# Two routed layers on eight cores: rows not chosen are normed twice and written once, and 20 instead of 24 halves of the output projection run in the last head pair

## The chip, the cores and the metric

The kernel runs on 8 cores of one Trainium2 chip, in two dies of four. Each core computes one of eight sequences by the same program. The metric is the time on the device, in microseconds, of the slowest core. Spans and rows are those of core 6, the slowest in the profiled execution.

## The reference

x is 8 x 2048 x 1024 in float32, one sequence a core. LN is a layer norm over the 1024 columns without gain or bias (eps 1e-5).

```
layer 0:  x = LN(x + attention(x))          16 heads of 64, causal, ALiBi slopes
          score = x . w_router ; top 1024 of the 2048 rows
          chosen rows: x += sigmoid(score) * (gelu(x W1 + b1) W2 + b2)
          x = LN(x)
layer 1:  x = LN(x + Wo (sigmoid(r) * wkv(k, v)))   time mixing with the row before
          score = x . w_r + b_r ; chosen: score above the 1024th largest
          chosen rows: x = gelu(x W1 + b1) W2 + b2  (added to x by the block that keeps it)
          x = LN(x)
```

In both layers the rows that are not chosen only pass through the second LN.

## The kernel before

A row tile is 128 rows; there are 16 of them (NT). A half is 128 rows by 512 columns, so the output projection has 32 halves, each eight matmuls of 128x512.

The program goes through five stages, and each engine has its own list for all of them: attention, first row tail, feed-forward of layer 0, mix, second row tail with the feed-forward of layer 1.

**Attention** (attn_tensor, attn_scalar, attn_vector) has 8 head pairs of 40 steps. WO_AT puts the first IN_LOOP = 24 halves of the output projection into the last 30 steps of the last head pair, all in bank 6. `at_step` says at which step after a half its row work runs: VectorE adds the half to the row tile (row_add, line 648), takes the moments, the product with the router's weights (row_dot, line 656) and the score, and compares scores.

**Ranks.** Row tile i is compared with all tiles before it (row_compare). TensorE turns the scores into a row and counts (exchange, with one slot each in EXCHANGES); VectorE reads the turned scores to R (line 695), compares the tile with itself (lines 707 and 709) and with the earlier ones (line 717). rank_a closes the first 12 tiles, one_hot and slot_mm turn ranks into ids of rows, slot_ids stores them, and gather_slots lets GpSimd fetch 4 x 128 chosen rows by indirect DMA as bf16 (XG, line 1212). turn_rows and turned transpose them into XTA. The last four tiles, rank_b and the second gather follow while TensorE already runs the first 32 groups of the up projection.

**Rows.** GpSimd (layer 0, lines 613 and 614) or ScalarE (layer 1) norms a tile in place and appends its score in four more columns; SyncE stores it to X1 or X3 (store_rows, line 999) and loads the next tile into one of five buffers XS (load_rows, line 992).

**Feed-forward.** ffn_tensor runs the up projection of slots 0 to 511 and then 512 to 1023 (line 1074, W1 in eight tiles W), and the down projection in 16 halves of 32 matmuls (line 1090) into four banks; ScalarE applies GELU (line 1134). ffn_vector has two parts in a row. First a pass over all 16 row tiles: SyncE loads a tile of X1 or X3 to XD, VectorE multiplies it by the factor of its second norm (line 1161), in layer 0 makes a bf16 copy, and SyncE stores both (ffn_sync, lines 1305 to 1314). Then for each 128 chosen rows the row tile XE, fetched again by GpSimd (line 1252) into one of three buffers, gets the two halves added (line 1189), is normed, and is scattered over what the pass has stored:

```
    for t in range(NT):
        x = k.XD[t % 2]
        e.wait_ge(s.xd0_in if t % 2 == 0 else s.xd1_in, 16 * (8 * l + t // 2 + 1))
        ...
        e.tensor_scalar(x, x, k.FT[:, t:t + 1], None, ALU.mult).then_inc(s.xd_f, 1)
    ...
    for j in range(8):
        ...
        for h in range(2):
            e.wait_ge(s.d_mm, 2 * n + h + 1)
            e.scalar_tensor_tensor(x[:, h * 512:h * 512 + 512], P[4 + 2 * (j % 2) + h], w if l == 0 else 1.0,
```

GpSimd's scatters wait for all of the pass's stores. FT comes from plain_variance on VectorE and two ScalarE operations (lines 1125 and 1127) ahead of the first GELU.

**Mix.** SyncE transposes X2B into XTM (line 1583), eight pieces for each of four blocks, and between the first and second block loads the router's weights of layer 1 (WRB, line 1590). VectorE sums them first of all (router_sum, line 931), then sets OM, which ScalarE's products PV (line 1468) wait for. GpSimd carries the last column of a block over (line 1535).

**Start.** SyncE asks for EV, BSP, CP, CB, IDENT, BOB, WRB and then two tiles of x (PR) for the bias pass; GpSimd's queue brings the weights and x transposed (XB).

## Time and profile before

| | us |
|---|---|
| runs | 1657.86, 1658.15, 1652.71 (median 1657.86) |
| the profiled execution | 1660.49 |
| its span, core 6 | 1658.9 |
| spans of cores 0 to 7 | 1650.5, 1657.8, 1643.4, 1651.9, 1658.1, 1646.6, 1658.9, 1648.4 |
| TensorE, VectorE, ScalarE, GpSimd busy | 1237.9, 744.6, 775.0, 264.5 |
| mean granted clock, cores 0 to 7 | 0.891, 0.890, 0.892, 0.890, 0.892, 0.892, 0.893, 0.892 |

The profiled execution's own time is 1.6 us more than the span of its slowest core. A busy share is a mean over five stages with different limits, so the table says little of what a change in one stage is worth. Times of rows are microseconds from the start of the span; a duration in the groups view is a mean over what the group holds. Where an engine waits, the row names the work that ended the wait.

### The profile page before, as it was taken

How to read it: one execution, taken by the hardware profiler on the slowest of the kernel's cores; microseconds unless marked ns; L12 is line 12 of the kernel's file. 1: busy time of each engine (PE TensorE's matmuls, PEld its weight loads, DVE VectorE, ACT ScalarE, POOL GpSimd, SP SyncE). 2: the span in 40 equal slices, each digit the busy share in tenths (PEclk: the TensorE clock that was granted, in tenths of full speed). 3: DMA queues.
4: the chain of work that ended last, by engine and by line, in shares of the span. 5: the costliest groups of instructions: out<-in, count | busy, mean ns of one | idle time of the engine just before them, and what ended most of it. 6: DMA issues, size and time to landing. Idle time of an engine off the chain costs nothing.

```text
span 1658.9 us, 20820 instructions; the slowest of 8 cores (1643.4 to 1658.9 us)
## 1 busy us (share of the span) xinstructions
PE 1237.9 (75%) x5917; PEld 504.5 (30%) x6033; DVE 744.6 (45%) x1575; ACT 775.0 (47%) x1264; POOL 264.5 (16%) x255
## 2 busy tenths in 40 slices
PE   2999899888878648997069527776777559992695
PEld 0333333223222224443024202332333234441242
DVE  0344543443346665201221149999999743101211
ACT  2678888787755313330022137666665343310221
POOL 4012110200001121100011113333233111000110
PEclk9999999999979878999579868898998879996798
DMA  9433330810045459598657532002114684896420
GB/s 174 69 89 90 90 90 1 153 52 1 25 103 126 104 90 172 122 179 211 199 164 133 135 70 63 13 14 65 51 57 120 142 126 104 152 205 181 146 66 38
DMA packets 64180, 173.49 MB, mean 105 GB/s; under 512 B 22341, under 2 KB 26949, under 8 KB 59080
## 3 DMA queue, kind: packets, MB, share of 16 engines
q0 software_dynamic: 20160, 77.63, 27.0%
q1 hardware_dynamic: 43912, 94.54, 19.3%
q8 instruction: 54, 0.88, 0.2%
q14 instruction: 54, 0.44, 0.1%
HBM read 169.98 MB, written 56.69 MB: 137 GB/s over the span
## 4 chain that ended last, share of the span: by engine, by line
PE 38%; DMA 21%; DVE 20%; issue 12%; ACT 4%; SPq 2%; POOL 1%; DVEq 1%; ACTq 0%; POOLq 0%
DMA X<-XD 8%; DMA y<-XD 7%; PE CX L367 6%; PE CX L1090 5%; PE P L1090 5%; PE SL L1074 5%; PE P L327 4%; PE SL L343 4%; DVE XL L1402 3%; PE P L320 3%; DVE AB L1424 2%; DVE AB L1414 2%; DMA XB<-xT 2%; DVE CXS L865 2%; DVE EK L1423 2%
## 5 line engine op out<-in xcount | busy, mean ns | idle before, releaser
L327 PE MATMUL P<-XB,WQK 128*128 128x512 bf16 x496 | 145.2, 390 | 29.5 <-DMA XB<-xT 28.8
L560 ACT ACTIVATE PB<-SL,BSP 128x512 bf16<-128x512 f32 (+1 forms) x240 | 133.1, 619 | 60.0 <-PE SL L343 58.7
L563 ACT ACTIVATE PB<-SL 128x1024 bf16<-128x1024 f32 x140 | 138.6, 1013 | 34.2 <-PE SL L343 32.5
L1134 ACT ACTIVATE H<-SL,CP 128x512 bf16<-128x512 f32 x128 | 87.3, 687 | 139.0 <-PE SL L1074 134.4
L1161 DVE TENSOR_SCALAR XD<-XD,STATS 128x1024 f32<-128x1024 f32 x32 | 24.0, 752 | 243.1 <-DMA XD<-X 243.1
L343 PE MATMUL SL<-QK 64*128 64x512 bf16 (+3 forms) x640 | 116.7, 361 | 12.2 <-ACT PB L563 7.8
L1074 PE MATMUL SL<-XTA,W 128*128 128x512 bf16 x496 | 117.1, 386 | 8.7 <-ACT H L1134 4.9
L1468 ACT ACTIVATE PV<-XTM,OM 128x512 f32<-128x512 bf16 x96 | 64.7, 720 | 104.7 <-DVE XL L1402 64.7
L1074 PE MATMUL SL<-XTB,W 128*128 128x512 bf16 x500 | 110.0, 379 | 2.9 <-DVE XTB L840 2.3
L1143 ACT ACTIVATE JA<-XE 128x1024 bf16<-128x1024 f32 x16 | 16.9, 1056 | 201.4 <-DVE XE L1189 201.4
L1360 PE MATMUL SL<-XL,KTA 128*128 128x512 bf16 x204 | 59.6, 427 | 57.0 <-DVE XL L1402 42.3
L858 DVE CAST QK<-P 128x512 bf16<-128x512 f32 x64 | 44.1, 689 | 124.3 <-PE P L327 121.9
L367 PE MATMUL CX<-PB,VTHI 128*128 128x512 bf16 (+3 forms) x310 | 86.7, 360 | 16.6 <-DVE CXS L865 12.8
L367 PE MATMUL CX<-PB,VTLO 128*128 128x512 bf16 (+3 forms) x315 | 85.3, 351 | 13.2 <-DVE CXS L865 9.5
L1086 PE MATMUL CX<-B2HL,CB 2*128 2x512 bf16 x16 | 6.5, 407 | 112.9 <-DVE XE L1189 110.1
L1090 PE MATMUL CX<-W,H 128*128 128x512 bf16 x378 | 86.6, 384 | 0.3
L1090 PE MATMUL P<-W,H 128*128 128x512 bf16 x379 | 85.1, 379 | 0.2
L343 PEld LDWEIGHTS SL<-QK 64*128 64x128 bf16 x640 | 31.6, 93 | 148.2 <-issue 147.6
L872 DVE TENSOR_TENSOR CTX<-CXS,REC 64x512 bf16<-64x512 f32 x64 | 51.3, 801 | 53.1 <-ACT REC L546 52.1
L327 PEld LDWEIGHTS P<-XB,WQK 128*128 128x128 bf16 x512 | 50.0, 100 | 81.5 <-issue 38.2
L1402 DVE SCALAR_TENSOR_TENSOR XL<-XTM,CP,PV 128x512 bf16<-128x512 bf16 x96 | 69.3, 781 | 9.4 <-ACT PV L1468 9.4
L320 PE MATMUL P<-WV,XB 128*128 128x512 bf16 x247 | 68.1, 383 | 1.8 <-DMA WV<-Wvh 1.2
(204 smaller groups left out, 2070.4 us busy)
## 6 DMA issues: line engine op xcount, KB each, us to landing
X<-XS SPq DMA_DIRECT2D x32, 514.0 KB, 6.0
W<-W1g POOLq DMA_DIRECT2D x16, 1024.0 KB, 19.2
XS<-X SPq DMA_DIRECT2D x32, 512.0 KB, 5.1
XD<-X SPq DMA_DIRECT2D x32, 512.0 KB, 4.5
W<-W2g POOLq DMA_DIRECT2D x12, 1024.0 KB, 17.4
PR<-x SPq DMA_DIRECT2D x16, 512.0 KB, 3.8
X<-PR SPq DMA_DIRECT2D x16, 512.0 KB, 5.0
X<-XD SPq DMA_DIRECT2D x16, 512.0 KB, 5.4
```

What stands on the lines that cost most here:

```text
L320: mm = e.matmul(out, k.XB[c][:, a * 128:(a + 1) * 128], k.WV[b][:, c * 512:(c + 1) * 512], start=(c == 0), stop=(c == NC - 1))
L327: mm = e.matmul(out, k.WQK[:, w0:w0 + 128], k.XB[c][:, b * 512:b * 512 + 512], start=(c == 0), stop=(c == NC - 1))
L343: mm = e.matmul(sl[:, i * 512 + lo:(i + 1) * 512], k.KT[hp % 2][64 * i:64 * i + 64, kt * 128:(kt + 1) * 128], k.QT[hp % 2][64 * i:64 * i + ...
L367: mm = e.matmul(P[4 + i][:, lo:512], k.VT[hp // 4][:, v0:v0 + 128], k.PB[n % 4][:, i * 512 + lo:(i + 1) * 512], start=(kt == 0), stop=(kt ...
L560: ac = e.activation(pb[:, i * 512 + lo:(i + 1) * 512], sl[:, i * 512 + lo:(i + 1) * 512], AF.Exp, scale=0.125, bias=k.BSP[:, b:b + 1])
L563: ac = e.activation(pb, sl, AF.Exp, scale=0.125)
L1074: mm = e.matmul(P[i % 4], w[:, q + c * 128:q + c * 128 + 128], k.XTS[l][b][:, c * 512:c * 512 + 512], start=(c == 0), stop=(c == NC - 1))
L1090: mm = e.matmul(P[4 + 2 * (j % 2) + h], k.HB[j // 4][:, hc * 512 + (j % 4) * 128:hc * 512 + (j % 4) * 128 + 128], w[:, (hc % 4) * 1024 + h ...
L1134: e.activation(k.HB[b][:, hc * 512:hc * 512 + 512], P[i % 4], act, bias=k.CP[:, b1 + hc:b1 + hc + 1], scale=1.0).then_inc(s.h_done, 1)
L1360: mm = e.matmul(P[pj % 5], w[pi][:, c * 1024 + kc * 128:c * 1024 + kc * 128 + 128], k.XL[blk % 2][pi][:, kc * 512:kc * 512 + 512], start=( ...
L1402: e.scalar_tensor_tensor(xl[j][:, cols], k.XTM[:, c, 16:528], k.CP[:, 72 + 8 * j + c:73 + 8 * j + c], k.PV[j], ALU.mult, ALU.add).then_inc ...
L1468: e.activation(k.PV[j], k.XTM[:, c, 15:527], AF.Identity, scale=k.OM[:, 8 * j + c:8 * j + c + 1]).then_inc(s.lp_a, 1)
```

## The change

- **Rows.** The factor of the second norm is known from the variance of the first, so row tiles are normed twice at once (R2, N2 hold both factors and shifts). In layer 0 they go to X2 and, by a DMA of GpSimd's queue that casts, to X2B; in layer 1 they go to the output. The pass over XD, plain_variance and the XD and XDB tiles are gone.
- **Chosen rows.** They are gathered once, in float32, into eight tiles XE that stay. The ratio between once and twice normed is made by row_root (ScalarE) and slot_values (GpSimd, as three bf16 parts together with the score), travels with the ids through slot_mm (eight columns where there were two), and scale_slots and ScalarE make the bf16 tiles XG from XE. Before the down projection VectorE multiplies the eight XE by the ratio in place.
- **Order.** IN_LOOP is 20. The 12 halves behind the loop, their exchanges and VectorE's work on them stand in a new order written out by hand. TensorE's exchanges in the loop come one step later.
- **Comparison.** Line 707's comparison with the tile itself is part of the wide one.
- **Waits and places.** The four W1 loads behind the first gather wait for its last row tile. SyncE's IDENT and what follows wait for the last block of x. The router sum of layer 1 is taken in unit 4 of the mix. Layer 1 has seven XS buffers. XS is reloaded in layer 0 when both the store and the copy to X2B have landed.

```diff
-IN_LOOP = 24
+IN_LOOP = 20
 WO_AT = {k: (H // 2 - 1) * STEPS + 10 + math.ceil(k * 29 / IN_LOOP) for k in range(IN_LOOP)}
...
 def attn_tensor(e, k):
...
-        for kk in at_step(n, 2, 1):
+        for kk in at_step(n, 3, 1):
             if kk > 5:
...
 def slot_mm(e, k, l, b, j):
...
+    if j == 0 or j == 12:
+        e.wait_ge(s.val_set, 2 * l + (j == 12) + 1)
     e.wait_ge(s.oh_done, o + 1)
     for q in range(4):
-        mm = e.matmul(k.SLOT[b][:, 2 * q:2 * q + 2], k.OH[o % 2][:, 128 * q:128 * q + 128], k.IDP[:, j, :],
+        mm = e.matmul(k.SLOT[b][:, 8 * q:8 * q + 8], k.OH[o % 2][:, 128 * q:128 * q + 128], k.VAL[:, j, :],
...
 def rows_tail_tensor(e, k, l):
...
-    after = ({24: (8,), 27: (9,), 28: (10,), 29: (11,)} if l == 0 else {25: (9,), 27: (10,), 29: (11,)})
+    after = ({23: (6,), 24: (7,), 25: (8,), 26: (9,), 27: (10,), 28: (11,)} if l == 0
+             else {25: (9,), 27: (10,), 29: (11,)})
...
 def row_scale(e, k, l, i):
...
-    r = k.RR[:, i:i + 1]
     e.wait_ge(s.st_c, n + 1)
-    t = k.a(e.activation(r, k.VV[:, i:i + 1], AF.Ln, bias=k.CP[:, 173:174], scale=1.0))
+    k.a(e.activation(k.L2[:, i, 0:1], k.VV[:, i:i + 1], AF.Ln, bias=k.CP[:, 173:174], scale=1.0))
+    t = k.a(e.activation(k.L2[:, i, 1:2], k.VV[:, i:i + 1], AF.Ln, bias=k.CP[:, 177:178], scale=1.0 + EPS / 4))
     e.wait_ge(s.a_tick, t)
-    e.activation(r, r, AF.Exp, scale=-0.5).then_inc(s.st_r, 1)
+    e.activation(k.R2[:, i, :], k.L2[:, i, :], AF.Exp, scale=-0.5).then_inc(s.st_r, 1)
...
 def row_norm_gpsimd(e, k, i):
...
-    x = k.XS[0][xs_no(0, i)[0]]
+    b = xs_no(0, i)[0]
+    x = k.XS[0][b]
     e.wait_ge(s.scored, i + 1)
-    e.tensor_scalar(x[:, 0:D], x[:, 0:D], k.RR[:, i:i + 1], k.NM[:, i:i + 1], ALU.mult, ALU.add)
-    e.tensor_copy(x[:, D:XW], k.SC[:, i:i + 1].to_broadcast([128, 4])).then_inc(s.x1_n, 1)
-
-
+    e.wait_ge(s.x1_n, i + 1)
+    e.dma_start(out=k.X2B[128 * i:128 * i + 128, :], in_=x).then_inc(s[f"xc{b}_out"], 16)
+
...
+def slot_values(e, k, l, b):
...
+    t = k.g(e.tensor_copy(val[:, :, 2:4], sg))
+    e.wait_ge(s.g_tick, t)
+    t = k.g(e.tensor_tensor(res, sg, val[:, :, 2:4], ALU.subtract))
+    e.wait_ge(s.g_tick, t)
+    t = k.g(e.tensor_copy(val[:, :, 4:6], res))
+    e.wait_ge(s.g_tick, t)
+    t = k.g(e.tensor_tensor(res, res, val[:, :, 4:6], ALU.subtract))
+    e.wait_ge(s.g_tick, t)
+    e.tensor_copy(val[:, :, 6:8], res).then_inc(s.val_set, 1)
+
...
+def rows_tail_scalar(e, k, l, scaled, squared, normed, inverted=None):
 
     for q in range(squared, 14):
+        if q == 10 and l == 0:
+            inverted()
         for t in range(scaled, q):
...
...
 def row_compare(e, k, l, i):
...
+    g, w = k.G[i % 2], 128 * (i + 1)
+    if i >= 12:
+        e.tensor_scalar(g[:, 1536:w], k.R[:, 1536:w], me, None, ALU.is_ge, ALU.add, accum_out=k.CB_[:, i:i + 1])
+        w = 1536
+    e.tensor_scalar(g[:, 0:w], k.R[:, 0:w], me, None, ALU.is_ge, ALU.add,
+                    accum_out=k.CA[:, i:i + 1]).then_inc(s.g_cmp, 1)
...
+def scale_slots(e, k, l, b, q):
+
+    slot_rows(e, k, l, b, q)
+    if b == 1:
+        e.wait_ge(k.s.tr_mm, 8 * l + 4)
+    e.tensor_scalar(k.XGS[l][q], k.XE[4 * b + q], k.SV[:, 4 * b + q, 1:2], None, ALU.mult).then_inc(k.s.xg_v, 1)
...
 def attn_vector(e, k):
...
+    assert scored == 8 and compared == 6
+    row_score(e, k, 0, 8)
+    row_add(e, k, 0, 20)
+    row_add(e, k, 0, 21)
+    row_moments(e, k, 0, 9)
+    row_dot(e, k, 0, 10)
+    normalise(last)
+    row_add(e, k, 0, 22)
+    row_add(e, k, 0, 23)
+    row_score(e, k, 0, 9)
+    row_moments(e, k, 0, 10)
+    row_dot(e, k, 0, 11)
+    row_score(e, k, 0, 10)
+    row_compare(e, k, 0, 6)
+    row_moments(e, k, 0, 11)
+    row_compare(e, k, 0, 7)
+    row_add(e, k, 0, 24)
+    row_score(e, k, 0, 11)
+    row_compare(e, k, 0, 8)
+    row_add(e, k, 0, 25)
+    row_compare(e, k, 0, 9)
+    row_add(e, k, 0, 26)
+    row_compare(e, k, 0, 10)
+    row_add(e, k, 0, 27)
+    row_compare(e, k, 0, 11)
+    row_moments(e, k, 0, 12)
+    row_dot(e, k, 0, 12)
+    row_score(e, k, 0, 12)
+    row_dot(e, k, 0, 13)
...
 def load_rows(e, k, l, i):
...
+        if l == 0:
+            e.wait_ge(s[f"xc{b}_out"], 16 * (times - 1))
     src = k.X0 if l == 0 else k.X2
...
-def plain_variance(e, k, l):
-
-    s = k.s
-    t = k.v(e.tensor_tensor(k.FT, k.VV, k.RR, ALU.mult))
-    e.wait_ge(s.v_tick, t)
-    e.tensor_tensor(k.FT, k.FT, k.RR, ALU.mult).then_inc(s.f_v, 1)
...
 def ffn_vector(e, k, l):
...
-    for t in range(NT):
-        x = k.XD[t % 2]
-        e.wait_ge(s.xd0_in if t % 2 == 0 else s.xd1_in, 16 * (8 * l + t // 2 + 1))
-        if t == 0:
-            e.wait_ge(s.f_a, l + 1)
-        e.tensor_scalar(x, x, k.FT[:, t:t + 1], None, ALU.mult).then_inc(s.xd_f, 1)
-        if l == 0:
-            if t >= 2:
-                e.wait_ge(s.xb0_out if t % 2 == 0 else s.xb1_out, 16 * (t // 2))
-            e.wait_ge(s.xd_f, t + 1)
-            e.tensor_copy(k.XDB[t % 2], x).then_inc(s.xd_n, 1)
+    w = k.EW
+    if l == 0:
+        e.tensor_scalar(w, k.SV[:, :, 0], -80.0, None, ALU.max).then_inc(s.gw_v, 1)
+        e.wait_ge(s.xg_a, 2)
+        for j in range(8):
+            e.tensor_scalar(k.XE[j], k.XE[j], k.SV[:, j, 1:2], None, ALU.mult).then_inc(s.xe_set, 1)
+        e.wait_ge(s.gw_a, 1)
+        t = k.v(e.tensor_scalar(w, w, 1.0, 2.0, ALU.add, ALU.mult))
+        e.wait_ge(s.v_tick, t)
+        e.tensor_copy(k.IDS, w).then_inc(s.id_s, 1)
+        e.wait_ge(s.xg_a, 4)
+        for j in range(8):
+            e.tensor_scalar(k.XE[j], k.XE[j], k.SV[:, j, 1:2], None, ALU.mult).then_inc(s.xe_set, 1)
     for j in range(8):
         n = 8 * l + j
...
 def gather_slots(e, k, l, b):
...
-        e.indirect_dma_start(out=k.XGS[l][q], out_offset=None, in_=k.XM[l][0:1536, :] if b == 0 else k.XM[l],
-                             in_offset=bass.IndirectOffsetOnAxis(ap=k.IDI[:, 4 * b + q:4 * b + q + 1], axis=0)
-                             ).then_inc(s[f"xg{q}_in"], 16)
+        j = 4 * b + q
+        e.indirect_dma_start(out=k.XE[j], out_offset=None, in_=k.DST[l][0:1536, :] if b == 0 else k.DST[l],
+                             in_offset=bass.IndirectOffsetOnAxis(ap=k.IDI[:, j:j + 1], axis=0)
+                             ).then_inc(s[f"xe{j}_in"], 16)
...
 def rows_gpsimd(e, k):
...
+    for i in range(12):
         row_norm_gpsimd(e, k, i)
+    slot_values(e, k, 0, 0)
+    row_norm_gpsimd(e, k, 12)
     gather_slots(e, k, 0, 0)
+    e.wait_ge(s.xe3_in, 16)
     for g in range(4, 8):
         load_w(e, k, g, k.w1d[0][g])
     for i in range(13, 16):
...
 def ffn_sync(e, k, l):
...
-    def plain_in(t):
-        if t >= 2:
-            e.wait_ge(s.xd0_out if t % 2 == 0 else s.xd1_out, 16 * (8 * l + t // 2))
-        e.dma_start(out=k.XD[t % 2], in_=k.XM[l][128 * t:128 * t + 128, 0:D]).then_inc(
-            s.xd0_in if t % 2 == 0 else s.xd1_in, 16)
-
-    def plain_out(t):
-        e.wait_ge(s.xd_f, NT * l + t + 1)
-        if l == 0:
-            e.wait_ge(s.xd_n, t + 1)
-            e.dma_start(out=k.X2B[128 * t:128 * t + 128, :], in_=k.XDB[t % 2]).then_inc(
-                s.xb0_out if t % 2 == 0 else s.xb1_out, 16)
-        e.dma_start(out=dst[128 * t:128 * t + 128, :], in_=k.XD[t % 2]).then_inc(
-            s.xd0_out if t % 2 == 0 else s.xd1_out, 16)
-
-    plain_in(0)
-    for t in range(NT):
-        if t + 1 < NT:
-            plain_in(t + 1)
...
 def mix_vector(e, k):
...
 def mix_vector(e, k):
     s, P = k.s, k.P
     e.memset(k.ST, 0.0).then_inc(s.st_set, 1)
-    router_sum(e, k, 1)
     e.tensor_scalar(k.OM, k.CP[:, 72:96], -1.0, 1.0, ALU.mult, ALU.add).then_inc(s.om_set, 1)
     e.wait_ge(s.dec_a, 1)
...
+        if u == 4:
+            router_sum(e, k, 1)
         for i in tiles_at(u, 1):
             row_moments(e, k, 1, i)
         for kk in halves_at(u):
...
 def sync_program(e, k):
...
     e.dma_start(out=k.BSP, in_=k.bspd).then_inc(s.bsp_in, 16)
     e.dma_start(out=k.CP, in_=k.cpack).then_inc(s.cp_in, 16)
     e.dma_start(out=k.BITS, in_=k.cbits).then_inc(s.cb_in, 16)
+    e.wait_ge(s.xb3_in, 16)
     e.dma_start(out=k.IDENT, in_=k.idd).then_inc(s.id_in, 16)
     e.dma_start(out=k.BOB, in_=k.bod.to_broadcast([128, D])).then_inc(s.bo_in, 16)
     e.dma_start(out=k.WRB, in_=k.wrd[0].to_broadcast([128, D])).then_inc(s.wr_in, 16)
```

What stands in a row on VectorE behind the last head pair, in the first row tail (JV and G take the comparisons, R the turned scores, XS a row tile, CN the counts, ROW the scores, factors and shifts). Before, the comparisons of tiles 8 and 9 are neighbours:

```order
L691 TENSOR_TENSOR CN<-CN,P 128x7
L695 COPY R<-P 128x128
L707 TENSOR_SCALAR JV,STATS<-R,STATS 128x128
L709 SCALAR_TENSOR_TENSOR JV,STATS<-R,STATS,CB 128x128
L717 TENSOR_SCALAR G_56,STATS<-R,STATS 128x1024
L691 TENSOR_TENSOR CN<-CN,P 128x8
L695 COPY R<-P 128x128
L707 TENSOR_SCALAR JV,STATS<-R,STATS 128x128
L709 SCALAR_TENSOR_TENSOR JV,STATS<-R,STATS,CB 128x128
L717 TENSOR_SCALAR G_57,STATS<-R,STATS 128x1152
```

In the changed kernel, from the comparison of tile 7 on:

```order
L749 TENSOR_TENSOR CN<-CN,P 128x6
L753 COPY R<-P 128x128
L765 SCALAR_TENSOR_TENSOR JV,STATS<-R,ROW_52,CB 128x128
L771 TENSOR_SCALAR G_63,STATS<-R,ROW_52 128x1024
L706 SCALAR_TENSOR_TENSOR XS_108,STATS<-SL,XS_108 128x512
L735 TENSOR_SCALAR ROW_50<-STATS 128x2
L736 SCALAR_TENSOR_TENSOR STATS<-STATS 128x1
L738 TENSOR_SCALAR ROW_52<-STATS 128x1
L749 TENSOR_TENSOR CN<-CN,P 128x7
L753 COPY R<-P 128x128
L765 SCALAR_TENSOR_TENSOR JV,STATS<-R,ROW_52,CB 128x128
L771 TENSOR_SCALAR G_62,STATS<-R,ROW_52 128x1152
```

The addition of a half of tile 12 and the score of tile 11 now stand between the comparisons, and the comparison with the tile itself has gone. On SyncE, behind the first row tail, stood the pass (B2F is the bias of the down projection; X is X1, X2 or X3 by its place):

```order
L1299 DMA B2F<-b 2x1024
L1305 DMA XD_122<-X 128x1024
L1305 DMA XD_123<-X 128x1024
L1312 DMA X2B<-XDB_124 128x1024
L1314 DMA X<-XD_122 128x1024
L1305 DMA XD_122<-X 128x1024
L1312 DMA X2B<-XDB_125 128x1024
L1314 DMA X<-XD_123 128x1024
```

and there stands now, with the last store of a row tile ahead of it and the transposes of the mix behind:

```order
L1093 DMA X<-XS_106 128x1024
L1352 DMA B2F<-b 2x1024
L1620 DMA_TRANSPOSE XTM<-X2B 128x4x128 x8
L1627 DMA WRB<-wr 128x1024
L1620 DMA_TRANSPOSE XTM<-X2B 128x4x128 x8
```

Fourteen more tiles of the pass stood there; none is left, and the router's weights are now loaded behind the wait for all scatters. Ahead of VectorE's first eviction of the down projection in layer 0 stood 16 pairs such as these (XD and XDB the pass's tiles, XE the chosen rows):

```order
L1161 TENSOR_SCALAR XD_122<-XD_122,STATS 128x1024
L1166 CAST XDB_124<-XD_122 128x1024
L1161 TENSOR_SCALAR XD_123<-XD_123,STATS 128x1024
L1166 CAST XDB_125<-XD_123 128x1024
L1174 TENSOR_SCALAR STATS<-XE_126 128x1
L1176 TENSOR_SCALAR STATS<-STATS 128x1
L1178 RECIPROCAL STATS<-STATS 128x1
L1189 SCALAR_TENSOR_TENSOR XE_126,STATS<-CX,STATS,XE_126 128x512 x2
```

where now eight multiplies of XE stand, the last four of them here:

```order
L1236 TENSOR_SCALAR XE_134<-XE_134,STATS 128x1024
L1236 TENSOR_SCALAR XE_135<-XE_135,STATS 128x1024
L1236 TENSOR_SCALAR XE_136<-XE_136,STATS 128x1024
L1236 TENSOR_SCALAR XE_137<-XE_137,STATS 128x1024
L1238 TENSOR_SCALAR STATS<-STATS 128x8
L1240 RECIPROCAL STATS<-STATS 128x8
L1258 SCALAR_TENSOR_TENSOR XE_130,STATS<-CX,STATS,XE_130 128x512 x2
```

The evictions of line 1189 are those of line 1258 in the changed kernel.

## Rows read from the trace of the kernel before

**Rows 1.** The page's costliest groups, line 1161: busy us, mean ns | idle before it, releaser.

```profile
L1161 DVE TENSOR_SCALAR XD<-XD,STATS 128x1024 f32<-128x1024 f32 x32 | 24.0, 752 | 243.1 <-DMA XD<-X 243.1
```

**Rows 2.** The waits, TensorE for VectorE: us in total, times, longest.

```profile
PE CX L1086 <- DVE XE L1189: 110.1, 2, 63.6
```

**Rows 3.** The timeline of TensorE, both down stages: start, us, then the instructions.

```profile
750.89 0.37 PE L1086 MATMUL CX<-B2HL,CB 2*128 2x512 bf16 x1 [1.46 <-ACT H L1134]
...
843.85 0.58 PE L1086 MATMUL CX<-B2HL,CB 2*128 2x512 bf16 x1 [63.59 <-DVE XE L1189]
...
929.20 5.34 PE L1090 MATMUL P<-W,H 128*128 128x512 bf16 x24
...
1472.65 0.37 PE L1086 MATMUL CX<-B2HL,CB 2*128 2x512 bf16 x1 [1.35 <-ACT H L1134]
...
1550.18 0.58 PE L1086 MATMUL CX<-B2HL,CB 2*128 2x512 bf16 x1 [46.47 <-DVE XE L1189]
...
1574.94 0.39 PE L1086 MATMUL P<-B2HL,CB 2*128 2x512 bf16 x1
...
1582.27 0.39 PE L1086 MATMUL CX<-B2HL,CB 2*128 2x512 bf16 x1
...
1635.63 5.34 PE L1090 MATMUL P<-W,H 128*128 128x512 bf16 x24
```

**Rows 4.** Four stretches: us; busy PE, PEld, DVE, ACT, POOL; clock, DMA share, GB/s.

```profile
475.00:566.00 91.00, 74.69 (x328) 26.90 (x333) 59.30 (x198) 43.49 (x73) 12.34 (x18) 0.91 0.42 100
570.00:604.00 34.00, 19.52 (x111) 8.57 (x113) 21.54 (x67) 6.76 (x14) 4.06 (x6) 0.80 0.49 109
...
780.00:844.00 64.00, 0.41 (x3) 0.10 (x1) 15.90 (x26) 1.49 (x2) 0.00 (x0) 0.54 0.66 212
862.00:935.00 73.00, 72.22 (x321) 30.99 (x326) 12.96 (x56) 15.12 (x30) 14.86 (x16) 1.00 0.64 141
```

**Rows 5.** The timeline of TensorE, the first matmul on x's second block.

```profile
38.57 3.57 PE L327 MATMUL P<-XB,WQK 128*128 128x512 bf16 x8 [4.75 <-DMA XB<-xT]
```

**Rows 6.** The page's DMA queues: packets, MB, share of 16 engines' span.

```profile
q0 software_dynamic: 20160, 77.63, 27.0%
q1 hardware_dynamic: 43912, 94.54, 19.3%
```

**Rows 7.** The page's DMA issues: KB each, us to landing.

```profile
BOB<-bo SPq DMA_DIRECT2D x1, 512.0 KB, 12.9
```

**Rows 8.** The groups of VectorE from 570 to 604: busy us, mean ns | idle before.

```profile
L717 DVE TENSOR_SCALAR_CACHE_REDUCE G<-R,STATS 128x896 bf16<-128x896 f32 (+4 forms) x5 | 7.0, 1404 | 0.0
L648 DVE SCALAR_TENSOR_TENSOR XS<-SL,XS 128x512 f32<-128x512 f32 x4 | 2.7, 688 | 5.5 <-PE SL L428 5.5
...
L656 DVE SCALAR_TENSOR_TENSOR JV<-XS,WRB 128x1024 bf16<-128x1024 f32 x2 | 2.5, 1226 | 0.0
L707 DVE TENSOR_SCALAR_CACHE_REDUCE JV<-R,STATS 128x128 bf16<-128x128 f32 x4 | 1.4, 346 | 1.1 <-DVE R L695 1.1
```

**Rows 9.** The timeline of TensorE, two waits of the first row tail.

```profile
575.72 3.57 PE L428 MATMUL SL<-WO,CTX 128*128 128x512 bf16 x8 [10.62 <-DVE CTX L872]
...
638.35 1.89 PE L1074 MATMUL SL<-XTA,W 128*128 128x512 bf16 x8 [2.05 <-ACT H L1134]
```

**Rows 10.** Line 1212 from 611 to 620, the first four gathers of layer 0.

```profile
DMA to landing us min/median/max: 5.2/6.3/9.3
```

**Rows 11.** The chain that ended last, from 957 to 993: start, us, what.

```profile
957.21 2.56 SPq L1583
...
979.77 7.89 POOL XTM L1535
...
992.27 2.71 DMA XTM<-X2B
```

**Rows 12.** The timeline of ScalarE, its first product of the mix.

```profile
970.77 15.65 ACT L1468 ACTIVATE PV<-XTM,OM 128x512 f32<-128x512 bf16 x24 [31.06 <-DVE OM L1392]
```

**Rows 13.** The timeline of GpSimd, a small copy beside a comparison.

```profile
601.16 0.24 POOL L614 COPY XS<-STATS 128x4 f32<-128x4 f32 x1
```

More of the change, by code:

```diff
@@ L25 @@
 NT = T // 128
-XW = D + 4
 BF = ml_dtypes.bfloat16
@@ L823, in rows_tail_vector @@
         row_score(e, k, l, t)
-    plain_variance(e, k, l)
-    for t in range(compared, NT):
+    for t in range(12, NT):
         row_compare(e, k, l, t)
@@ L1337, in tiles_at, with turns_at @@
     return [i for i in range(11) if unit_of(i)[1] + lag == u]
+def turns_at(u):
+    return [i for i in range(11) if unit_of(i)[1] + (5 if i % 4 == 3 else 4) == u]
 def halves_at(u):
@@ L1627, in scalar_program @@
     attn_scalar(e, k)
-    late = [kk // 2 for kk in range(1, IN_LOOP, 2) if WO_AT[kk] + 2 >= NSTEP]
-    first = IN_LOOP // 2 - len(late)
-    rows_tail_scalar(e, k, 0, first - 1, first, 0)
     ffn_scalar(e, k, 0)
```

283 lines of the change are left out of this document (131 added, 152 removed).

## The prediction

> **What bounds the kernel now.** I read the costliest groups first, then the waits by engine, then TensorE's timeline in the two stages they point to. The costliest wait in the kernel is VectorE's at line 1161: 32 multiplies of the plain pass, 24.0 us of work, 243.1 us of waiting for XD to arrive [rows 1]. VectorE runs in order, and behind these multiplies stand the evictions of the down projection. So TensorE, which has four banks for its halves, stops at the fifth: 110.1 us in 2 waits [rows 2]. The timeline places them [rows 3]. In layer 0 the down stage starts at 750.89, stands 63.59 us before 843.85 and ends at 929.20 + 5.34 = 934.54. In layer 1 it starts at 1472.65, stands 46.47 us before 1550.18 and ends at 1635.63 + 5.34 = 1640.97. Undisturbed, a half takes 1582.27 - 1574.94 = 7.33 us. The granted clock is 0.54 while it stands, near the lower level of 1.2 GHz, and 1.00 (2.4 GHz) over the 73 us from 862 [rows 4]. That pass alone ends the two stages late. The rest of the path is TensorE in attention and VectorE in the two row tails and the mix.
>
> **The change part by part**, against the profiled execution's own 1660.5 us (2.6 above the median of the runs).
>
> *Plain pass gone (line 1161, its loads and stores).* Rows now leave the attention tail already normed twice, and the gathered rows are taken back by a ratio. TensorE has 16 halves to do, 16 x 7.33 = 117.3 us, with no release missing. Layer 0: 183.65 - 117.3 = **66.4 us** saved. Layer 1: 168.32 - 117.3 = **51.0 us**. What takes VectorE's place ahead of the evictions is eight multiplies of an XE tile, 752 ns each by the same operation in rows 1, so 6.0 us, within the 14.7 us of the first two halves. The eight XE tiles stay in SBUF from the first gather, so the late gathers vanish from GpSimd's queue too. W2's loads run beside less traffic than before and come no later. Those two terms could be 3 us less each, if the evictions lag a little, and hardly more.
>
> *The start.* SyncE now waits for the last block of x before it asks for IDENT, BOB, WRB and the first two PR tiles. Before, they are in flight while TensorE waits for x, whose second block lets it go at 38.57 [rows 5]. They are 512 KB each [rows 7], 2.1 MB in four. SyncE's queue moved 94.54 MB in 19.3% of 1658.9 us, 0.295 MB/us; the software queue 77.63 MB in 27.0%, 0.173 MB/us [rows 6]. So 7.1 us by the one and 12.1 by the other; 0 if the loads of x are held by something of their own. I take **7.1**, since these tiles move on SyncE's queue. From 38.57 on TensorE is the pace, so it stays on the path.
>
> The Trainium skill (DMA: Bandwidth & Descriptors, Queues, rings and completion order) says that each DMA engine takes packets in turn from the queues that have work. By that the early loads cost x their full share, the same 7.1 and no other sum.
>
> *Four halves leave the last head pair.* In 475 to 566 TensorE is busy 74.69 of 91 us and VectorE 59.30 [rows 4]. A half is eight matmuls, 1.89 us at full clock [rows 9], four are 7.6. If TensorE paces this loop it ends **7.6** earlier; between 0 (rows of XS late) and 11 (its stalls shrink too). The four halves run again behind the loop, but in the 10.62 us in which TensorE waited for the last normalisation [rows 9], so they cost nothing. Without that gap they would cost 7.6.
>
> *The new order on VectorE.* From 570 to 604 VectorE is busy 21.54 of 34 us [rows 4], and waits for TensorE between comparisons. The new order puts row additions there. Added: four additions at 0.688, two comparisons at about 1.4, two dots at 1.226 and some 1.5 us of small operations, 9.5 us; taken away: four diagonal comparisons of 0.346 [rows 8], leaving 8.1. Against 12.5 us of idle time this fits with 4 us over; I take **2**. Ends: 6 gained (half of the idle time), 8 lost (nothing hidden). The last-but-one step, one-hot and gather, is as before; its products are eight columns wide and the new values come from GpSimd, ahead of need.
>
> *The gathers.* The four W1 loads now wait for the fourth gather. The last gather took 9.3 us, the median 6.3 [rows 10]: 3 us less. Each tile must then be scaled, 0.75 us [rows 1], before it is turned. Net **2.0** in each layer, between -1 and 3.
>
> *ScalarE ahead of the first GELU.* Two operations and the wait for VectorE's plain variance go. TensorE waited 2.05 us there in layer 0 [rows 9]: **2.05** gained. In layer 1 four row norms stand ahead as well, I take **1.0**; ends 0 and 2.
>
> *From layer 0 to the mix.* ScalarE starts at 970.77, after WRB and its router sum [rows 12]. The router sum is moved into the mix, so ScalarE needs only the first four transposes: issued by 957.21 + 2.56, landed 2.71 later by the chain's like step, 962.5 [rows 11]. **8.3** gained; 5 if the transposes still crawl beside the load of OTB. The sum itself (1.3 us) and the shorter comparisons (0.346 less, 128 columns more) cancel in the mix.
>
> *GpSimd.* Each row in layer 0 now also issues a copy to X2B, and SyncE's next load into that buffer waits for it as well as for the store. Five buffers at 91 us for 12 rows cover one more transfer; I cost it at 0. Without cover it delays the loop, the first rival.
>
> Sum: 7.1 + 7.6 + 2.0 + 2.0 + 2.05 + 66.4 + 8.3 + 2.0 + 1.0 + 51.0 = 149.5 us; 1660.5 - 149.5 = **1511 us**.
>
> **The rivals.**
> - *The first row tail gives nothing.* Additions wait for rows of XS, whose buffers are held by two transfers, or TensorE's in-order exchanges wait for comparisons. For it: the loop has one bank for all in-loop halves, and VectorE is busy 65% of it. Against: fewer rows fall into the loop. The terms 7.6, 2.0, 2.0 and 2.0 go: 1525; with the 8 us of the bad end, 1533. Chance 0.20.
> - *The start gives nothing*, since x's own loads set their pace whatever runs beside them: 1518. Chance 0.08.
> - *More than the sum*: start at 12.1 and loop at 11 give 8.4 more, 1503. Chance 0.05.
> - *Something else holds the evictions*: a gather late under load, or W2. The last W2 load could land after its turn. If half of the two stalls stays, 58.7 us: 1570. Chance 0.03.
> - *GpSimd is held by VectorE* (the slower one). The ranks now need six tiny GpSimd operations in a row, four times. Such a copy, 128x4, took 7.89 us at 979.77, while VectorE ran its lerps without a break [rows 11]. If each of the 24 takes that with nothing to cover it, it is 189 us: 1511 + 189 = 1700. It decides from 149.5 / 24 = 6.2 us each. Against it: beside VectorE's comparisons a 128x4 copy took 0.24 us [rows 13], and the first values are asked for only after several comparisons. Chance 0.025.
> - *The waits only move* and the time stays: the stalls are replaced by ones of their length. Nothing in the profile speaks for it. Chance 0.01.
>
> The page behind the fifth: the Trainium skill (SBUF — State Buffer, Who interferes with whom) has VectorE and GpSimd take a port pair as a lock for a whole instruction. The slow copy agrees with it; by that rule an operation is held for one VectorE instruction at a time unless the next one wins again.
>
> **How the numbers follow.** My forecast, all terms about as taken, has 0.605; its own spread is 1503 to 1519. With the rivals: 0.605, 0.20, 0.08, 0.05, 0.03, 0.025, 0.01. The range runs from 1496 (the rival of more, and the 2.6 us by which the profiled execution exceeds the median, with 4 for the unknown terms' good ends) to 1535 (the first rival at its bad end, with 2 over). It leaves out the last three rivals and edges of the others. A difference of 0.5%, 8 us, is about what a measurement of this kernel can tell. Faster by more than that: all but the last two, 0.965; within it 0.01; slower 0.025.
>
> **What the profile would show.** Right: no line with XD; no wait of TensorE for VectorE above 2 us in either down stage, each some 117 us from its first to its last matmul; the first matmul on x's second block near 31 rather than 38.6; the last context product some 15 us earlier; ScalarE's first PV some 5 us after the first transposes' end with no router sum ahead; GpSimd's small operations under 1 us each. Wrong: a wait at line 1258's releases; additions of the tail waiting for XS; a copy to X2B that lands later than its store.

## The result, and the profile after

The changed kernel takes 1522.97 us (median of 4 runs, 1509.87 to 1599.79) beside 1658.01; the ratio is 0.9156, 95% interval 0.9082 to 0.923. In some runs the cores of one die show a lower clock and the time is longer (1599.79 here): they are left out of every ratio and of the two times given for a_best and for a_values_x4, while the other medians hold them. The ratio here rests on 1509.87, 1514.06 (a run outside the four), 1514.51 and 1531.42, the last of which is the profiled execution. The forecast was 1511, with 1496 to 1535. The median of 1522.97 lies midway between 1514.51 and 1531.42; three of the four runs that the ratio rests on are within 4 us of 1511.

The profiled execution needs one look before its stages can be compared. The view of the cores:

```profile
core 0: 1529.5 us, clock 0.914
...
core 6: 1511.8 us, clock 0.927
...
die 0 (median of its cores): 1516.4 us, clock 0.923
die 1 (median of its cores): 1507.3 us, clock 0.930
```

Core 0 is the slowest, and core 6, from which all rows of before come, is 17.7 us shorter. The stretch from 640 to 690 on core 0 (columns as in [rows 4]):

```profile
640.00:690.00 50.00, 48.31 (x263) 22.33 (x268) 16.39 (x36) 15.02 (x22) 3.89 (x4) 0.81 0.49 104
```

and on core 6, with the piece of the tail that answers to [rows 4] 15 us earlier, and the start of the down stage of layer 0:

```profile
555.00:589.00 34.00, 22.47 (x141) 10.52 (x142) 28.95 (x88) 8.45 (x23) 9.50 (x15) 0.90 0.57 155
...
640.00:690.00 50.00, 48.48 (x301) 23.87 (x306) 18.00 (x38) 18.04 (x27) 4.50 (x5) 1.00 0.55 124
...
736.00:739.00 3.00, 3.00 (x9) 1.02 (x8) 0.00 (x0) 0.00 (x0) 0.00 (x0) 0.53 1.08 175
739.00:742.00 3.00, 3.00 (x16) 1.37 (x14) 0.00 (x0) 0.00 (x0) 0.00 (x0) 1.00 0.91 131
```

TensorE is busy for more than 48 of the 50 us on both cores, but core 0 was granted 0.81 of its clock and did 263 matmul records where core 6 did 301. Cores 0 and 1 alone show it in this execution, so I compare core 6 with core 6. TensorE's timeline there:

```profile
30.09 3.57 PE L331 MATMUL P<-XB,WQK 128*128 128x512 bf16 x8 [4.24 <-DMA XB<-xT]
469.00 3.57 PE L432 MATMUL P<-WO,CTX 128*128 128x512 bf16 x8 [5.20 <-DMA WO<-Woh]
549.97 0.27 PE L371 MATMUL CX<-PB,VTHI 128*128 128x128 bf16 x2 [2.15 <-DVE PB L955]
559.67 1.89 PE L432 MATMUL SL<-WO,CTX 128*128 128x512 bf16 x8 [0.55 <-DVE CTX L937]
567.37 0.30 PE L441 MATMUL P<-CB,G 128*128 128x1 bf16 x6 [5.82 <-DVE G L771]
591.04 0.50 PE L486 MATMUL P<-VAL,OH 128*128 128x8 bf16 x8 [3.72 <-DVE OH L823]
611.94 0.63 PE L1153 MATMUL SL<-XTA,W 128*128 128x512 bf16 x1 [1.53 <-DVE XTA L881]
676.74 55.20 PE L1153 MATMUL SL<-XTB,W 128*128 128x512 bf16 x250 [1.16 <-DVE XTB L905]
733.40 0.37 PE L1165 MATMUL CX<-B2HL,CB 2*128 2x512 bf16 x1 [1.46 <-ACT H L1209]
749.74 0.38 PE L1165 MATMUL P<-B2HL,CB 2*128 2x512 bf16 x1
757.07 0.39 PE L1165 MATMUL P<-B2HL,CB 2*128 2x512 bf16 x1
849.67 2.75 PE L1169 MATMUL P<-W,H 128*128 128x512 bf16 x12
1376.58 0.37 PE L1165 MATMUL CX<-B2HL,CB 2*128 2x512 bf16 x1 [1.44 <-ACT H L1209]
1391.22 0.38 PE L1165 MATMUL P<-B2HL,CB 2*128 2x512 bf16 x1
1488.57 5.34 PE L1169 MATMUL P<-W,H 128*128 128x512 bf16 x24
```

No row inside the two down stages has a wait above 0.16 us: they last 852.42 - 733.40 = 119.0 us and 1493.91 - 1376.58 = 117.3, where [rows 3] had 183.65 and 168.32. ScalarE's first product of the mix, GpSimd's new operations of the first ranks, and SyncE's transposes:

```profile
879.58 5.71 ACT L1503 ACTIVATE PV<-XTM,OM 128x512 f32<-128x512 bf16 x9 [21.98 <-DMA XTM<-X2B]
```

```profile
573.97 0.23 POOL L648 TENSOR_TENSOR ROW<-ROW,STATS 128x12 f32<-128x12 f32 x1
574.33 0.21 POOL L650 CAST VAL<-ROW 128x24 bf16<-128x24 f32 x1
...
575.77 0.31 POOL L658 CAST VAL<-ROW 128x24 bf16<-128x24 f32 x1
```

```profile
861.29 20.31 SPq L1620 DMA_TRANSPOSE XTM<-X2B  x8
```

PV now waits for XTM and not for OM [rows 12], and a small GpSimd operation takes 0.21 to 0.31 us. The page's queues: SyncE's moves 56.72 MB where [rows 6] had 94.54, the software queue as much as before.

```profile
q0 software_dynamic: 20160, 77.60, 27.7%
q1 hardware_dynamic: 32392, 56.72, 12.0%
```

For all runs below I read the same marks off TensorE's timeline on each of the 8 cores and took the median of each stretch (us). *Start* ends with the first matmul on x's second block, *attention* with the last context product, *tail* with the first matmul of the up projection, *up* with the first down matmul on a tile W, *down* with the last matmul; *to mix* ends with TensorE's first matmul of the mix. Both *up* columns also hold the first matmuls of the down stage, which took 1.7 us longer on some cores of every kernel (last section). Without them, up to the first matmul of the down stage, up 0 and up 1 take 123.5 and 124.7 us before, 121.8 and 123.2 in the changed kernel.

| | start | attention | tail | up 0 | down 0 | to mix | mix, tail 1 | up 1 | down 1 |
|---|---|---|---|---|---|---|---|---|---|
| before | 38.8 | 526.9 | 61.7 | 128.4 | 177.3 | 38.5 | 372.7 | 129.6 | 159.6 |
| changed | 29.9 | 518.7 | 60.6 | 126.1 | 113.1 | 30.2 | 370.5 | 128.1 | 113.1 |
| a_same | 30.0 | 517.8 | 61.2 | 126.2 | 113.1 | 30.9 | 371.4 | 128.1 | 113.1 |
| b_no_pass | 37.7 | 527.5 | 60.6 | 127.7 | 113.1 | 39.0 | 366.0 | 128.5 | 113.1 |
| b_pass_unread | 38.5 | 525.3 | 61.5 | 127.7 | 148.2 | 45.9 | 372.0 | 128.6 | 113.1 |
| b_xb_wait | 30.0 | 525.8 | 60.7 | 128.4 | 176.6 | 38.4 | 372.1 | 128.9 | 159.1 |
| a_no_xb_wait | 37.6 | 518.3 | 60.9 | 126.0 | 113.1 | 30.3 | 371.4 | 128.1 | 113.1 |
| a_router_first | 29.9 | 518.9 | 60.8 | 126.1 | 113.1 | 39.0 | 370.0 | 129.1 | 113.1 |
| a_loop24 | 29.8 | 528.7 | 60.5 | 126.0 | 113.1 | 31.3 | 370.5 | 128.1 | 113.1 |
| a_tail_late | 29.9 | 516.4 | 59.5 | 127.7 | 113.1 | 30.4 | 371.7 | 128.9 | 113.1 |
| a_traffic | 30.3 | 518.7 | 61.0 | 136.6 | 113.4 | 29.5 | 371.5 | 136.1 | 124.0 |

### The profile page after: what moved, and what is told of

Its sections match the earlier page's. It is cut to its first block, busy times and chain, and to the rows that moved or that the text cites. A ratio compares the mean times of both kernels' runs of the same rounds, so it can differ in the third digit from the quotient of the medians.

```text
span 1529.5 us, 20546 instructions; the slowest of 8 cores (1504.7 to 1529.5 us)
## 1 busy us (share of the span) xinstructions
PE 1249.2 (82%) x5917; PEld 508.2 (33%) x6033; DVE 717.4 (47%) x1455; ACT 782.8 (51%) x1277; POOL 258.8 (17%) x264
## 3 DMA queue, kind: packets, MB, share of 16 engines
q1 hardware_dynamic: 32392, 56.72, 12.0%
## 4 chain that ended last, share of the span: by engine, by line
PE 54%; DVE 21%; issue 12%; ACT 5%; DMA 5%; POOL 1%; SPq 1%; DVEq 1%; ACTq 0%; another core or an unknown queue 0%; POOLq 0%
PE SL L1153 15%; PE CX L1169 7%; PE P L1169 7%; PE CX L371 7%; PE P L331 5%; PE SL L347 5%; DVE XL L1434 3%; PE P L324 3%; DVE AB L1456 3%; DVE AB L1446 2%; DVE EK L1455 2%; DVE CXS L930 2%; PE P L432 2%; DMA XB<-xT 2%; DMA WO<-Woh 1%
## 5 line engine op out<-in xcount | busy, mean ns | idle before, releaser
L1153 PE MATMUL SL<-XTA,W 128*128 128x512 bf16 x496 | 129.9, 417 | 5.3 <-DVE XTA L881 3.2
L1153 PE MATMUL SL<-XTB,W 128*128 128x512 bf16 x500 | 114.5, 390 | 3.0 <-DVE XTB L905 2.3
L1503 ACT ACTIVATE PV<-XTM,OM 128x512 f32<-128x512 bf16 x96 | 64.6, 720 | 99.7 <-DVE XL L1434 66.0
L1153 PEld LDWEIGHTS SL<-XTA,W 128*128 128x128 bf16 x512 | 52.0, 105 | 68.3 <-issue 43.6
L1153 PEld LDWEIGHTS SL<-XTB,W 128*128 128x128 bf16 x512 | 51.0, 100 | 66.1 <-issue 17.5
```

Source lines behind the costliest of these rows:

```text
L1153: mm = e.matmul(P[i % 4], w[:, q + c * 128:q + c * 128 + 128], k.XTS[l][b][:, c * 512:c * 512 + 512], start=(c == 0), stop=(c == NC - 1))
L1503: e.activation(k.PV[j], k.XTM[:, c, 15:527], AF.Identity, scale=k.OM[:, 8 * j + c:8 * j + c + 1]).then_inc(s.lp_a, 1)
```

## The experiments

Names with a_ are edits of the changed kernel, with b_ of the kernel before.

**a_same**, no edit.

> The changed kernel again, as the measure for the other runs. My account of its trace (core 6, stage by stage) gives 147 us less than before: 1508 to 1515 us, ratio 0.912.

1517.91 us, ratio 0.9154 (0.9127 to 0.9181). The changed kernel's own runs differ by up to 6 us here (1513.51 to 1519.26) and by some 3 us in their middle from chip to chip (1514.3 above); a difference of that size below is read from the table, not from the total.

**b_no_pass**

```diff
 def ffn_vector(e, k, l):
-    for t in range(NT):
-        x = k.XD[t % 2]
...
 def ffn_gpsimd(e, k, l):
...
-    e.wait_ge(s.xd0_out, 16 * 8 * (l + 1))
-    e.wait_ge(s.xd1_out, 16 * 8 * (l + 1))
...
 def ffn_sync(e, k, l):
-    plain_in(0)
-    for t in range(NT):
...
```

> The kernel before with the plain pass left out (its loads, multiplies and stores; X2 and X2B are filled from x during attention instead, and the output's rows that are not chosen are not written). Theory one, the pass is all that holds the evictions: both stalls go and nothing else moves, 64.6 + 51.0 = 115.6 us less, 1542 us, ratio 0.930. Theory two, something behind it holds them too (the gathers into three buffers, W2): no more than half of it, 1600 us. Theory three, the added copies in attention cost: then the last head pair ends later than 565 us.

1539.05 us, ratio 0.9285 (0.9254 to 0.9317). Its TensorE timeline in layer 0 (core 6) starts and ends with

```profile
753.05 0.37 PE L1090 MATMUL CX<-B2HL,CB 2*128 2x512 bf16 x1 [1.25 <-ACT H L1138]
...
865.04 5.34 PE L1094 MATMUL P<-W,H 128*128 128x512 bf16 x24
```

and there is no wait between: 870.38 - 753.05 = 117.3 us. With the pass go its place on VectorE and GpSimd's waits for its stores, so this run gives the two one price together. With both gone, the gathers into three buffers and W2 hold nothing. Of the 118.7 us, 110.7 lie in the two down columns; 6.7 lie in the mix, where this kernel reads a filled X2B and unnormed rows, and I don't count them to the pass.

**b_pass_unread**

```diff
-        e.tensor_scalar(x, x, k.FT[:, t:t + 1], None, ALU.mult).then_inc(s.xd_f, 1)
...
     def plain_out(t):
-        e.wait_ge(s.xd_f, NT * l + t + 1)
+        e.wait_ge(s.xd0_in if t % 2 == 0 else s.xd1_in, 16 * (8 * l + t // 2 + 1))
```

> The kernel before with all transfers of the pass, but VectorE doesn't multiply: SyncE stores what it has loaded (the factor of the second norm is left out, and X2B gets zeros). If the cost was VectorE's place in the queue, 1542 to 1560 us: the pass starts at 668 instead of 694 us and is over before the ninth half, and a stall of at most 10 us is left in layer 0. If the cost was the traffic, or GpSimd's scatters that wait for all its stores and so keep the three XE buffers, 1590 us or more, with TensorE's wait on line 1189's evictions still above 25 us in layer 0, but from the seventh half on instead of the fifth.

1586.66 us, ratio 0.9584 (0.9555 to 0.9613): both theories held, each in one layer. Layer 1 has no wait left; layer 0 keeps one. TensorE, SyncE, GpSimd and VectorE on core 6:

```profile
751.14 0.37 PE L1086 MATMUL CX<-B2HL,CB 2*128 2x512 bf16 x1 [1.25 <-ACT H L1134]
856.28 0.58 PE L1086 MATMUL P<-B2HL,CB 2*128 2x512 bf16 x1 [31.79 <-DVE XE L1182]
```

```profile
839.79 0.43 SPq L1307 DMA_DIRECT2D X<-XD  x1
```

```profile
844.24 1.02 POOL L1266 DMA_INDIRECT X2B<-XE,IDS  x1 [89.45 <-issue]
```

```profile
854.22 0.15 DVE L1167 TENSOR_SCALAR STATS<-XE 128x1 f32<-128x1 f32 x1 [55.70 <-DMA XE<-X,IDS]
```

The last store of the pass goes out at 839.8, as late as with VectorE in it (840.7 before): the transfers alone set the pass's pace. They were slow at first: on core 6 of before the stores to X go out at 706.8, 736.6, 754.6 and 778.2 us, then one every 6 us, and the DMA share from 700 to 777 is 0.98; which other load slowed them no run tells. GpSimd is idle 89.45 us before the first scatter; the row names no releaser, but by the code it waits there for the stores, and it starts 4.5 us behind the last one. So the first of three XE buffers is gathered anew only then. VectorE waits for it, and TensorE, ten halves on, for VectorE. The scatters end later too: from the down stage's end to the mix it takes 7.4 us more than before. My 668 for the pass's start was wrong: its stores still waited for the factor, to 696. So taking VectorE out of the pass leaves 32 us of the stall in layer 0 (35 in the table's median, of 64) and 7 more on the way to the mix: more than half of layer 0's stall is still there by the scatters' wait and the three buffers. No run takes out the scatters' wait alone.

**b_xb_wait** and **a_no_xb_wait**, the same line put in and taken out:

```diff
+    e.wait_ge(s.xb3_in, 16)
     e.dma_start(out=k.IDENT, in_=k.idd).then_inc(s.id_in, 16)
```

> The kernel before with one line of the change: SyncE waits for x's last block before IDENT, BOB, WRB and PR. If the start's gain stands alone, 7 to 8.5 us less (1650), with the first matmul on x's second block at 30 instead of 38.6. If attention's own pace swallows it (its last head pair began only 5.7 us earlier on core 6 of the changed kernel), 3 to 6 us less.

> The changed kernel without SyncE's wait for x's last block. The early loads take their share of the DMA engines again: first matmul on x's second block at 38 to 39 instead of 30 us and 8 us more in all, 1523 us beside 1515. If the wait is worth less on the faster kernel, 2 to 5 us more.

1649.0 us, ratio 0.9951 (0.9934 to 0.9967), 8.1 below before by the ratio; and 1523.74 us, ratio 0.9185 (0.9125 to 0.9245). The start column moves by 8.7 and by 7.7, and nothing else does by more than 1.1. On core 6 x's second block, first in b_xb_wait, then in a_no_xb_wait:

```profile
29.39 3.57 PE L327 MATMUL P<-XB,WQK 128*128 128x512 bf16 x8 [4.59 <-DMA XB<-xT]
```

```profile
38.82 2.96 PE L331 MATMUL P<-XB,WQK 128*128 128x512 bf16 x8 [2.67 <-DMA XB<-xT]
```

**a_router_first**

```diff
     e.memset(k.ST, 0.0).then_inc(s.st_set, 1)
+    router_sum(e, k, 1)
...
-        if u == 4:
-            router_sum(e, k, 1)
```

> The changed kernel with the router sum of layer 1 back at the start of the mix, so that OM, and with it ScalarE's first PV, waits for WRB, whose load is issued behind the eight transposes (881.7 us on core 6) and landed 3.7 us after issue before. 881.7 + 3.7 + 1.3 for the sum + 0.8: PV at 887.5 instead of 879.6, 8 us more, 1523 us. If the transposes of XTM alone set the first PV, 0 to 2 us more.

1523.98 us, ratio 0.9186 (0.914 to 0.9231); *to mix* 8.1 to 8.9 us longer. ScalarE waits for OM again, and VectorE for WRB:

```profile
885.59 15.65 ACT L1502 ACTIVATE PV<-XTM,OM 128x512 f32<-128x512 bf16 x24 [31.09 <-DVE OM L1425]
```

```profile
883.85 1.22 DVE L1020 TENSOR_SCALAR_CACHE_REDUCE JV<-WRB 128x1024 bf16<-128x1024 f32 x1 [31.16 <-DMA WRB<-wr]
```

**a_loop24**

```diff
-IN_LOOP = 20
+IN_LOOP = 24
...
-        for kk in at_step(n, 3, 1):
+        for kk in at_step(n, 2, 1):
             if kk > 5:
...
-    row_score(e, k, 0, 8)
-    row_add(e, k, 0, 20)
...
+    normalise(last)
+    rows_before_ranks(e, k, 0, IN_LOOP // 2, IN_LOOP // 2 - 1, scored, compared)
```

> The changed kernel with the loop and the tail as before: 24 halves in the last head pair, exchanges one step earlier, and the old order behind it. My account of the traces: from the first half of the output projection to the last context product 90.3 us before and 81.2 after, from there to the gather's issue 46.7 and 47.6. So 9 us more in the loop and 1 less behind it, 8 us more, 1523 us. If the loop's gain came from the exchanges' lag or from bits of the rest, 3 us more or less.

1525.99 us, ratio 0.9196 (0.9134 to 0.9259). Attention is 10.0 to 10.9 us longer; from the first half of the output projection to the last context product it takes 90.1 us (median of the cores; before 90.4, changed 81.3). From there to the first product of the one-hots it takes 39.3, before 40.1, changed 40.8 and a_same 40.3: the new order gains nothing. The run takes back the four halves and the later exchanges together, so it doesn't tell their shares in the loop's gain apart.

**a_tail_late**

```diff
-    row_moments(e, k, 0, 12)
-    row_dot(e, k, 0, 12)
-    row_score(e, k, 0, 12)
-    row_dot(e, k, 0, 13)
-    rows_tail_vector(e, k, 0, 13, 13)
+    rows_tail_vector(e, k, 0, 12, 12)
...
         row_add(e, k, l, kk)
+    if l == 0:
+        row_moments(e, k, 0, 12)
...
-    row_norm_gpsimd(e, k, 12)
     gather_slots(e, k, 0, 0)
+    row_norm_gpsimd(e, k, 12)
```

> The changed kernel with the moments and score of tile 12 and the dots of tiles 12 and 13 moved from between the last comparison and rank_a (584.6 to 588.6 us) to behind the gather's issue, where VectorE idles 6.1 us, and GpSimd's norm of tile 12 behind the gathers. Rank, one-hots and gathers come 3.5 us earlier and nothing is late behind them: 3.5 us less, 1511.5 us. If ScalarE's squares of tiles 13 to 15, which stand behind tile 12's factor and ahead of its scaling of XG, come late, 0 to 1 us less.

1512.71 us, ratio 0.9126 (0.9078 to 0.9174). The one-hots start 37.8 us after the last context product instead of 40.8 and 40.3 (a_same), but from the gather's issue to the up projection it takes 14.9 instead of 13.1 and 13.9. In the tail column 1.1 to 1.7 us are left. The rest went where neither theory looked. ScalarE on core 6:

```profile
598.82 1.13 ACT L680 ACTIVATE XG<-XE,STATS 128x1024 bf16<-128x1024 f32 x1
601.68 1.15 ACT L680 ACTIVATE XG<-XE,STATS 128x1024 bf16<-128x1024 f32 x1 [1.72 <-DMA XE<-X,IDS]
```

It has no wait before it scales the first XG, so the squares of tiles 13 to 15 do hold it there: it starts 6.7 us after the gather's issue, on every core, where the changed kernel has 4.3 to 5.4. But its second XG waits for its gather, and the last of the four is VectorE's, which waits for the fourth gather. GpSimd and VectorE:

```profile
594.71 1.82 POOL L1282 DMA_INDIRECT XE<-X,IDS  x1 [0.30 <-issue]
596.84 1.67 POOL L1282 DMA_INDIRECT XE<-X,IDS  x1 [0.30 <-DVE ROW L738]
```

```profile
594.49 1.23 DVE L714 SCALAR_TENSOR_TENSOR JV<-XS,WRB 128x1024 bf16<-128x1024 f32 x1
596.46 1.22 DVE L714 SCALAR_TENSOR_TENSOR JV<-XS,WRB 128x1024 bf16<-128x1024 f32 x1
603.07 0.75 DVE L848 TENSOR_SCALAR XG<-XE,STATS 128x1024 bf16<-128x1024 f32 x1 [2.78 <-DMA XE<-X,IDS]
```

The third and fourth gathers take 1.82 and 1.67 us to issue where the changed kernel needs 0.95 each, and they stand beside the two dots that this run moved there. On all eight cores the fourth issue ends 6.4 us after the first began, and 4.7 to 4.8 us in the changed kernel: 1.6 us, about what was lost.

**a_best**

```diff
-    for kk in range(IN_LOOP if l == 0 else 22, 2 * NT):
+    for kk in range(IN_LOOP if l == 0 else 22, 30):
...
         slot_mm(e, k, l, 0, j)
+    wo_half(e, k, l, 30)
+    wo_half(e, k, l, 31)
```

> The changed kernel with the moved work of a_tail_late in both layers, and on TensorE the last two halves of the output projection behind the products of the one-hots instead of ahead of the count of tile 11 (a_tail_late's VectorE waited 2.25 us there). Layer 0: 2.5 us by a_tail_late on core 6 and 2.3 more; layer 1: 2.8 us of moments, dot and score leave the path. About 7 us less, 1508 us. If only layer 0 moves, 1511.

1510.43 and 1510.93 us, so no interval. The one-hots come at 35.8 us in layer 0, 5.0 earlier than in the changed kernel, and the step behind the gather's issue takes 15.6 us, 2.5 more. It is alike in layer 1: the gather's issue comes 2.0 us earlier than in the changed kernel and 2.8 earlier than in a_same, and 2.0 and 1.5 are given back. Here the gathers take their 0.95 us to issue, and ScalarE is what holds: it scales its two XG in one go, without a wait for either gather, and TensorE on core 6 waits for it.

```profile
600.86 1.86 PE L529 MATMUL CX<-CB,XG 128*128 128x128 bf16 x16 [7.08 <-ACT XG L686]
```

The time is lower than the medians of all other kernels here, but by less than one kernel differs between chips.

**a_traffic**

```diff
 def ffn_sync(e, k, l):
...
+    for t in range(NT):
+        if t >= 2:
+            e.wait_ge(s.tr0 if t % 2 == 0 else s.tr1, 16 * (8 * l + t // 2))
+        e.dma_start(out=k.XX[128 * t:128 * t + 128, :], in_=k.X0[128 * t:128 * t + 128, :]).then_inc(
+            s.tr0 if t % 2 == 0 else s.tr1, 16)
```

> The changed kernel with 16 copies of 512 KB from X0 to an unused tensor in each layer, on SyncE's queue where the pass stood, two in flight, that no engine waits for. This is the pass's traffic without its place on VectorE and GpSimd. If the pass cost only through what waited for it, 0 to 2 us more: no wait of TensorE in either down stage. If the traffic itself is felt (W1's and W2's loads, the second gather, the first transposes of the mix beside the last copies), 5 to 20 us more, and the row that shows it is a wait of TensorE for W, XTB or of ScalarE for XTM.

1548.18 us, ratio 0.932 (0.9294 to 0.9346): 30 us more, beyond both theories. The table places them: 10.5 in up 0, 8.1 in up 1, 10.9 in down 1. The second gather of layer 0 lands (line 1280, core 6, in the changed kernel; then line 1281 here)

```profile
DMA to landing us min/median/max: 5.6/5.9/6.0
```

```profile
DMA to landing us min/median/max: 9.1/16.7/22.2
```

and TensorE on core 6 waits for its transposed rows and in layer 1 for W2:

```profile
674.18 1.01 PE L528 MATMUL CX<-CB,XG 128*128 128x128 bf16 x8 [4.30 <-DVE XG L849]
685.88 1.01 PE L528 MATMUL CX<-CB,XG 128*128 128x128 bf16 x8 [4.86 <-DVE XTB L906]
...
1412.93 3.52 PE L1170 MATMUL CX<-W,H 128*128 128x512 bf16 x8 [2.64 <-DMA W<-W2g]
1418.94 2.88 PE L1170 MATMUL CX<-W,H 128*128 128x512 bf16 x8 [2.48 <-DMA W<-W2g]
```

The copies run faster than the pass did, all issued from 655 to 718, beside the gather; the pass's stores began at 695, behind it. So this doesn't price the pass's own traffic. It shows that the gather and W2 have little to spare.

**a_values_x4**

```diff
-    t = k.g(e.tensor_copy(val[:, :, 2:4], sg))
...
+    for again in range(4):
+        t = k.g(e.tensor_copy(val[:, :, 2:4], sg))
...
```

> The changed kernel with four of slot_values' six GpSimd operations done four times over (same values), 12 more in each of the 4 calls. They take 0.21 to 0.32 us each and 0.36 with the wait for one another, so 4.3 us a call; the first ranks' values are ready 15 us (layer 0) and 8.6 us (layer 1) ahead of the first product that asks for them: no change, 1515 us. The slower rival of the prediction would make it 48 times what one costs beside VectorE: over 1600 us.

1516.88 and 1515.89 us, so no interval, and no column of the table (30.0, 517.3, 61.6, 126.1, 113.1, 31.4, 371.7, 127.4, 113.1) is more than 0.5 us above a_same. The slower rival is out: 48 more operations cost nothing.

**a_w1_early**

```diff
-    e.wait_ge(s.xe3_in, 16)
...
-    e.wait_ge(s.xe3_in, 32)
```

> The changed kernel without the waits for the fourth gather ahead of W1's loads. From the gather's issue to the first matmul of the up projection it took 16.0 and 15.6 us before and takes 14.1 and 13.8. If the four loads of 1 MB behind the gathers slow them, 3 us more in each layer, 6 us in all, 1521 us. If the gathers' pace is their own, 0 to 1 us.

1519.32 us, ratio 0.9146 (0.9121 to 0.917), not to be told from a_same. From the gather's issue to the up projection it takes 14.7 us in either layer (median of the cores), with the wait 13.1 and 13.3 (a_same: 13.9 and 13.8), before 14.0 and 13.3. So the wait is worth 0.8 to 1.6 us a layer, and what the scaling of the gathered rows adds is about as much: 14.7 against 14.0 and 13.3. The whole time is too coarse to show it.

## Why the prediction came out as it did

Its terms against core 6's two traces:

| step | predicted | measured | from |
|---|---|---|---|
| start | 7.1 | 8.5 | 38.57 to 30.09 |
| four halves fewer in the loop | 7.6 | 9.1 | 474.78 to 565.09; 469.00 to 550.24 |
| new order on VectorE | 2.0 | -0.9 | last context to gather's issue, 46.7; 47.6 |
| gather, layer 0 | 2.0 | 1.9 | issue to up projection, 16.0; 14.1 |
| ScalarE ahead of GELU, layer 0 | 2.05 | 1.7 | first to second half of up, 66.5; 64.8 |
| stall, layer 0 | 66.4 | 64.6 | 183.65; 119.0 |
| to the mix | 8.3 | 9.1 | down's end to PV, 36.2; 27.2 |
| gather, layer 1 | 2.0 | 1.8 | 15.6; 13.8 |
| ScalarE, layer 1 | 1.0 | 1.5 | 67.5; 66.0 |
| stall, layer 1 | 51.0 | 51.0 | 168.32; 117.33 |

The measured terms add up to 148.3 us. Of the start's 8.5, 2.7 had gone on this core by the first half of the output projection (474.78 to 469.00), and 1.5 came from the tail of layer 1: 147.1, which is 1658.9 - 1511.8.

That the whole is off by only 2.4 us is in part luck. The start, the loop and the way to the mix gave 3.7 us more than forecast, the new order gave 2.9 less, and layer 0's stall 1.8 less through a clock drop on this one core.

*The plain pass.* Mechanism and size are right, and shown by b_no_pass. Layer 0's stage took 119.0 us and not 117.3 on core 6: its first two halves took 16.3 us and not 14.7, with the granted clock at 0.53 from 736 to 739 and TensorE busy throughout. On the other seven cores it took 117.3, so the price was right there. The text named only VectorE's place as the cause. b_pass_unread shows a second hold behind it in layer 0, the scatters that wait for the pass's stores. The change removes both, so the sum didn't suffer; in layer 1 VectorE's place was the whole of it (113.1 in the table without a wait left).

*The start* was sized by the lower of two rates, 7.1; it is 8.5 here and 8.8 in the median of the cores, between the ends. That the DMA engines are shared by turns, as the Trainium skill (DMA: Bandwidth & Descriptors, Queues, rings and completion order) has it, agrees with both runs on that line. The rival that it gives nothing is out.

*The loop* was mis-sized by 1.5: 9.1 and not 7.6, within 0 to 11, so some of TensorE's stalls went too. a_loop24 returns it, with the exchanges a step earlier as well, so the halves' own share isn't shown. The rival that the first tail gives nothing is out for this term.

*The new order* is the step that failed: 2.0 gained was forecast, and nothing came, or a loss of 0.9. I had counted idle time (12.5 us) against work added (8.1), and so far it was right: VectorE is busy 28.95 of 34 us where it was 21.54 [rows 4], and the four halves did run in the gap ahead of the last normalisation, where TensorE now waits 0.55 us and not 10.62 [rows 9]. But each comparison stands in a chain from VectorE to TensorE's exchange and back, and the work was put into that chain: TensorE waits 5.82 us for the comparison of tile 6, and from the last comparison to rank_a (584.6 to 588.5) VectorE does the moments and score of tile 12 and the dots of tiles 12 and 13, while TensorE waits 3.72 at the end. a_tail_late and a_best show the end of it by moving them: the one-hots come 2.5 to 3.0 and 4.5 to 5.0 us earlier. What the work ahead of tile 6's comparison costs was not tried alone. Behind them stand the next in line: in a_tail_late the gathers' issue, slower beside VectorE's dots, and in a_best ScalarE.

*The gathers* came out right on core 6 by luck, as the reading was one core's. I took 9.3 us from [rows 10], the one slow landing on that core; by the medians of all cores the step was 14.0 us and is 13.1 to 13.9, and in layer 1 it doesn't change. The term is 0 to 1 and not 2.0.

*ScalarE ahead of GELU* was taken at 2.05 and 1.0. By the medians of all cores the stretch from the first matmul of the up projection to the first of the down stage goes from 123.5 to 121.8 us and from 124.7 to 123.2, and every edit of the changed kernel but a_traffic has the latter two: 1.7 and 1.5. b_no_pass, which drops the pass but keeps these operations, has 123.5 in layer 0. No run moves them alone.

*To the mix*: right, at 9.1 for 8.3, and shown by a_router_first. The eight transposes still take 20.3 us to issue and PV now waits for XTM, so the next limit should be there; no run tried it.

*GpSimd.* Copies to X2B land in 6.9 us in the median of the page and stores in 4.1, which the prediction named as a sign of trouble; no addition waits for XS on any core, so it cost nothing. The port rival had its price from a copy beside lerps, which read two SBUF tensors; beside the comparisons the new operations take 0.21 to 0.31 us. The Trainium skill (SBUF — State Buffer, Who interferes with whom) makes just this distinction: a VectorE instruction with two SBUF inputs contends with a GpSimd instruction that reads SBUF, one with a single input does not unless it runs in a two-port mode. The copy beside the lerps [rows 11] and the new operations' rows agree.

## What to carry to other kernels

A pass that only rewrites rows can cost its time twice over: by its place in an engine's order and by what waits for its stores. Take away one of the two alone on paper, and see which wait stands behind it, before either is given the whole price. Idle time on an engine is no room for work that stands inside a chain between two engines; put it behind the last step that another engine waits for, and look at what it will run beside there: the two dots of a_tail_late slowed the gathers that they were moved next to. And read a term of 1 or 2 us from all cores: one core's worst landing is no typical one.

## What the runs showed of the hardware

On core 6 of the changed kernel the granted clock was 1.00 from 700 to 733, TensorE then waited 1.46 us, and the clock was 0.53 from 736 to 739 while it was fully busy; it cost 1.7 us. The like wait of 1.44 us in layer 1 was followed by no such drop, but on core 0 the clock was 0.53 from 1394.5 to 1397.5, behind a wait of 1.35 us in layer 1. It comes and goes without a change of the program: in the 14 profiled executions the start of the down stage took 5.9 us instead of 4.2 in 84 of 224 cases (8 cores, two layers), behind waits of 1.25 to 1.46 us in either case. The kernel before has it on four cores in each layer, the changed one on one core in layer 0 and on four in layer 1.

In the profiled execution of the changed kernel cores 0 and 1 had a granted clock of 0.81 from 640 to 690 and the six others 1.00, with TensorE on all eight busy for 48 us or more of the 50.

An indirect gather of 128 rows takes GpSimd 0.95 us to issue, and 1.66 to 1.89 beside a dot of VectorE that reads two SBUF tensors (a_tail_late, third and fourth gather, all eight cores). One of 4 KB rows lands in 5.6 to 6.0 us in the changed kernel (second gather of layer 0) and in 9.1 to 22.2 us beside copies of 512 KB, two in flight. On GpSimd the norm of a 128x1024 tile takes 1.19 us, and 2.09 us at 587.57, beside such a dot.
